# Position scores and logits of an attention kernel laid out with eight heads innermost

**Profile.** How to read it: one execution, slowest core, us unless ns; L and a number is a source line. 1 busy time by engine, 2 the same in 40 slices (tenths; PEclk the granted TensorE clock), 3 DMA queues, 4 the chain that set the end, 5 groups by cost and what they waited for, 6 DMA issues and landing times.

```text
span 435.3 us, 7461 instructions
## 1 busy us (share of the span) xinstructions
PE 363.4 (83%) x2617; PEld 295.3 (68%) x2626; DVE 322.4 (74%) x925; ACT 199.3 (46%) x335; POOL 119.7 (27%) x93
## 2 busy tenths in 40 slices
PE   7099999589959998868676379996999989999996
...
DVE  1548756558835889988779999999899688855534
...
PEclk9589999969979999988969598998899999999999
DMA  7700059967996469847900000000000000000000
GB/s 275 275 14 2 2 204 277 191 222 237 172 231 217 164 127 240 232 157 109 148 0 2 2 0 0 2 2 1 2 0 26 1 2 2 27 0 2 24 2 24
DMA packets 53618, 39.33 MB, mean 90 GB/s; under 512 B 36295, under 2 KB 46927, under 8 KB 53326
## 3 DMA queue, kind: packets, MB, share of 16 engines
...
...
## 4 chain that ended last, share of the span: by engine, by line
PE 55%; DVE 21%; DMA 9%; SPq 8%; issue 4%; ACT 1%; POOL 1%; DVEq 0%; ACTq 0%
PE ps L1340 12%; SPq L446 7%; PE ps L1213 6%; PE ps L1146 5%; DMA RS<-pos_scratch 4%; DVE y L883 3%; PE ps L1323 3%; PE ps L1197 3%; DMA outV<-in_wffn 3%; PE ps L1325 3%; PE ps L1324 3%; DVE mx L843 2%; PE ps L1174 2%; DVE RS L806 2%; PE ps L1050 1%
## 5 line engine op out<-in xcount | busy, mean ns | idle before, releaser
L1340 PE MATMUL ps<-RE 128*128 128x128 f32 x512 | 63.6, 280 | 0.6 <-DVE x L1014 0.6
L1340 PEld LDWEIGHTS ps<-RE 128*128 128x128 f32 x512 | 61.5, 195 | 2.9 <-issue 1.8
L505 POOL TENSOR_TENSOR RS<-RS,mx 128x1232 f32<-128x1232 f32 x16 | 35.9, 2256 | 92.1 <-DVE mx L843 92.1
L698 ACT ACTIVATE RE<-ps,RL 128x512 f32<-128x512 f32 x64 | 43.7, 688 | 34.9 <-PE ps L1325 34.1
L509 POOL TENSOR_TENSOR RS<-RS,fac 128x1232 f32<-128x1232 f32 x16 | 36.0, 2252 | 46.9 <-DVE fac L853 46.8
L1014 DVE SCALAR_TENSOR_TENSOR x<-ps,RL,x 128x128 f32<-128x128 f32 x128 | 35.9, 343 | 15.1 <-PE ps L1340 14.6
L806 DVE TENSOR_TENSOR RS<-ps,RS 128x512 f32<-128x512 f32 (+1 forms) x48 | 27.1, 581 | 26.2 <-DMA RS<-pos_scratch 12.7
L1174 PE MATMUL ps<-keyh,qTh 128*128 128x512 f32 (+1 forms) x48 | 25.7, 535 | 21.2 <-DVE RS L806 20.9
L1213 PE MATMUL ps<-outV,RT 128*128 128x128 f32 (+1 forms) x320 | 40.0, 281 | 0.6 <-DVE y L872 0.5
L1213 PEld LDWEIGHTS ps<-outV,RT 128*128 128x128 f32 (+1 forms) x320 | 38.6, 197 | 2.2 <-issue 1.4
L1146 PE MATMUL ps<-hr,hqs 64*128 64x108 f32 x512 | 36.7, 296 | 2.8 <-DVE RZ L795 2.2
...
## 6 DMA issues: line engine op xcount, KB each, us to landing
...
```

The lines of the kernel that those rows point to most:

```text
L505: nc.gpsimd.tensor_tensor(s_heads(t), s_heads(t), wide(mx, t), ALU.subtract).then_inc(sm_sub, 1)
L698: nc.scalar.activation(ehT[:, j % EHR, :], ps[:, e1_bank(g, k), :], ACT.Silu, bias=eb1[:, k:k + 1]).then_inc(eh_done, 1)
L1340: last = nc.tensor.matmul(ps[:, e2_bank(g, e), D * k:D * k + D], ehT[:, (2 * j + i) % EHR, P * k:P * k + P], ew2[:, 2 * e + i, :], start=( ...
```

**Timings so far.**

| What | us |
|---|---|
| median of three runs (lowest to highest) | 437.98 (437.8 to 439.62) |
| profiled execution | 437.06 |
| its span | 435.3 |
| TensorE matmul busy | 363.4 (83%) |
| VectorE busy | 322.4 (74%) |
| ScalarE busy | 199.3 (46%) |
| GpSimd busy | 119.7 (27%) |
| both softmax reductions, L843 and L848, 16 of each | 22.6 and 22.9 |
| copies of position scores out of PSUM, L595 (ScalarE) and L795 (VectorE) | 16.3 and 18.8 |

**Computes.**

```python
hq = (q @ Wq).reshape(Bq, Lq, D_K, N_HEADS)
hk = (k @ Wk).reshape(Bq, Lk, D_K, N_HEADS)
hv = (v @ Wv).reshape(Bq, Lk, D_V, N_HEADS)
attn = jnp.einsum('bidn,bjdn->bijn', hq, hk)
idx = Lq - 1 - jnp.arange(Lq)[:, None] + jnp.arange(Lk)[None, :]
b_full = jnp.einsum('bidn,jdn->bijn', hq, head_r)
attn = attn + jnp.take_along_axis(b_full, idx[None, :, :, None], axis=2)
attn = attn + jnp.einsum('bjdn,d->bjn', hk, ub_w)[:, None, :, :]
d_full = jnp.einsum('jdn,d->jn', head_r, vb_w)
attn = attn + d_full[idx][None]
attn = attn / jnp.sqrt(jnp.asarray(D_MODEL, attn.dtype))
attn = jnp.where(attn_mask[..., None], -INF, attn)
attn = jax.nn.softmax(attn, axis=2)
out = jnp.einsum('bijn,bjdn->bidn', attn, hv)
out = out * jax.nn.sigmoid(q @ head_w)[:, :, None, :]
```

**Patch.** The innermost index of position scores, logits, keys, key bias and value rows becomes the head within its unit of eight; a token's 77 x 8 scores of a unit are then one contiguous piece, also after the skew. The skewed read is one DMA for a group's four batches and one unit (32 in all, of pieces of 2464 bytes) in place of one DMA per batch for both units (64 in all, of pieces of 308 bytes), and each waits for one stored unit. The copies out of PSUM write, and the two reductions read, elements that are 32 bytes apart. The key bias is computed with context rows on partitions, in 32 products of 16 columns in place of 8 of 308, and reaches its rows through a DRAM scratch with three DMAs in place of twelve. All five engines get new orders of steps, of which the start of SyncE's and a part of TensorE's are shown.

```diff
 UROW = UH * WIN
+UNJ = UH * J
...
-ub0 v0.1 r0.0.0 r0.0.1 r0.0.2 r0.0.3 r0.1.0 r0.1.1 r0.1.2 ri0.0 r0.1.3 ri0.1 ri0.2 ri0.3 r1.0.0 r1.0.1 r1.0.2 v1.1 r1.0.3 r1.1.0 r1.1.1 v2.1 v3.1
-r1.1.2 r1.1.3 ri1.0 ri1.1 ri1.2 ri1.3 vi0 vi1 vi2 vi3 r2.0.0 r2.0.1 r2.0.2 r2.0.3 r2.1.0 r2.1.1 r2.1.2 r2.1.3 ri2.0 r3.0.0 ri2.1 r3.0.1 r3.0.2 r3.0.3
...
+ub0 r0.0.0 r0.0.1 r0.0.2 r0.0.3 ri0.0.0 ri0.0.1 ri0.0.2 ri0.0.3 r0.1.0 r0.1.1 r0.1.2 r0.1.3 ri0.1.0 ri0.1.1 ri0.1.2 v0.1 v1.1 ri0.1.3 r1.0.0 r1.0.1
+vi0 r1.0.2 r1.0.3 r1.1.0 v2.1 r1.1.1 v3.1 vi1 r1.1.2 vi2 vi3 ri1.0.0 r1.1.3 ri1.0.1 ri1.0.2 ri1.0.3 ri1.1.0 ri1.1.1 ri1.1.2 ri1.1.3 r2.0.0 r2.0.1
...
-h1.0.0 h1.0.1 v1.1 r1.0.0 r1.0.1 v2.0 r1.0.2 r1.0.3 qw0 h1.1.0 h1.1.1 v2.1 c0 r1.1.0 r1.1.1 c1 v3.0 r1.1.2 r1.1.3 v3.1 c2 h2.0.0 q3 c3 h2.0.1 pt0
-r2.0.0 r2.0.1 pu0 r2.0.2 r2.0.3 h2.1.0 h2.1.1 pt1 c4 r2.1.0 r2.1.1 c5 c6 pu1 pv0 pt2 pv1 pu2 r2.1.2 r2.1.3 pv2 h3.0.0 h3.0.1 c7 r3.0.0 pt3 pu3 r3.0.1
...
+j0 j1 j2 j3 j4 j5 j6 j7 j8 j9 j10 j11 j12 j13 j14 j15 j16 j17 j18 j19 j20 j21 j22 j23 qw0 q0 j24 j25 j26 j27 j28 j29 ub0 j30 j31 j32 j33 j34 j35 j36
+j37 j38 j39 j40 j41 j42 j43 j44 j45 j46 j47 h0.0.0 h0.0.1 v0.0 r0.0.0 r0.0.1 r0.0.2 q1 r0.0.3 h0.1.0 v0.1 h0.1.1 v1.0 r0.1.0 r0.1.1 v1.1 r0.1.2 r0.1.3
+q2 h1.0.0 h1.0.1 v2.0 r1.0.0 r1.0.1 r1.0.2 r1.0.3 h1.1.0 h1.1.1 c0 v2.1 r1.1.0 r1.1.1 v3.0 c1 r1.1.2 r1.1.3 v3.1 c2 q3 h2.0.0 c3 h2.0.1 pt0 r2.0.0 pu0
+r2.0.1 pv0 r2.0.2 r2.0.3 pt1 h2.1.0 pu1 c4 c5 pv1 pt2 h2.1.1 pu2 c6 pv2 r2.1.0 r2.1.1 c7 r2.1.2 pt3 r2.1.3 pu3 h3.0.0 h3.0.1 pv3 r3.0.0 pt4 r3.0.1 pu4
...
-        scratch = nc.dram_tensor("vo_scratch", [B, NH, J, D], F32, kind="Internal").ap()
+        scratch = nc.dram_tensor("vo_scratch", [B, UNITS, J, UH * D], F32, kind="Internal").ap()
+        udram = nc.dram_tensor("u_scratch", [SEL, NJ], BF16, kind="Internal").ap()
...
-            hi, lo = (a[:, :, J * n:J * n + J] for a in (kh, kl))
+            hi, lo = (a[:, :, UNJ * (n // UH):UNJ * (n // UH) + UNJ].rearrange("p b (j n) -> p b j n", n=UH)[:, :, :, n % UH] for a in (kh, kl))
...
-            return view(s_tile(t), J)
+            return s_tile(t).rearrange("p (u j n) -> p u j n", u=UNITS, n=UH)
+
+        def by_head(a):
+            return a.rearrange("p (u n) -> p u n", u=UNITS)
...
-            return (view(pos[:, k % SLOTS, :], WIN)[:, i::2, :], view(ps[:, pair_bank(("r", n), i), 0:UH // 2 * WIN], WIN))
+            return (pos[:, k % SLOTS, :].rearrange("p (w n) -> p n w", n=UH)[:, i::2, :], view(ps[:, pair_bank(("r", n), i), 0:UH // 2 * WIN], WIN))
...
+                    sp.wait_ge(u_done, 3)
+                    for u in range(UNITS):
+                        sp.dma_start(udram[:, UNJ * u:UNJ * u + UNJ].rearrange("r (j n) -> j r n", n=UH), uparts[0:J, :, UH * u:UH * u + UH]).then_inc(u_out, 16)
+                    sp.wait_ge(u_out, 16 * UNITS)
                     sp.wait_ge(in_mask, 16 * 3)
-                    for k in range(3):
-                        sp.wait_ge(u_done, k + 1)
-                        for b in range(B):
-                            r = J + B * k + b
-                            sp.dma_start(view(mov[r:r + 1, 0:NJ], J), uparts[0:NH, k, J * b:J * b + J]).then_inc(u_rows, 16)
+                    sp.dma_start(mov[J:MROWS, 0:NJ], udram).then_inc(u_rows, 16)
...
-                    sp.dma_start(scratch[b].rearrange("n j m -> j n m"), vo[0:J, b % 2, :, :]).then_inc(vo_out[b], 16)
+                    sp.dma_start(scratch[b].rearrange("u j m -> j u m"), vo[0:J, b % 2, :, :].rearrange("p (u n) m -> p u (n m)", u=UNITS)).then_inc(vo_out[b], 16)
...
-                    rows = scratch[b].rearrange("n j m -> (n j) m")
+                    rows = scratch[b].rearrange("u j (n m) -> (u j n) m", m=D)
...
-                    g, s = n
-                    for u in range(UNITS):
-                        k = units["r", (g, u, s)]
-                        sp.wait_ge(pos_out[k % SLOTS], 16 * (k // SLOTS + 1))
-                    if n == (0, 0):
+                    g, u, s = n
+                    k = units["r", n]
+                    sp.wait_ge(pos_out[k % SLOTS], 16 * (k // SLOTS + 1))
+                    if n == (0, 0, 0):
                         sp.wait_ge(wq_lo, 1)
-                    if n == (1, 0):
+                    if n == (1, 0, 0):
                         for b in range(B):
                             sp.wait_ge(vo_out[b], 16)
                     if g >= 2:
                         sp.wait_ge(pt_done, 3 * GT * (g - 1))
                     block = posd[NBLK * g + s]
-                    for b in range(B):
-                        skewed = bass.AP(block.tensor, block.offset + b * BLK * UNITS * UROW + BLK - 1, [[UNITS * UROW - 1, BLK], [WIN, NH], [1, J]])
-                        sp.dma_start(s_heads(GT * g + b)[BLK * s:BLK * s + BLK], skewed).then_inc(in_pos[g], 16)
+                    skewed = bass.AP(block.tensor, block.offset + u * UROW + (BLK - 1) * UH, [[UNITS * UROW - UH, BLK], [BLK * UNITS * UROW, B], [1, UNJ]])
+                    at = GT * g % RING * NJ
+                    sp.dma_start(view(RS[BLK * s:BLK * s + BLK, at:at + GT * NJ], NJ)[:, :, UNJ * u:UNJ * u + UNJ], skewed).then_inc(in_pos[g], 16)
...
-                    return a[:, t % SR, :].unsqueeze(2).to_broadcast([P, NH, J])
+                    return by_head(a[:, t % SR, :]).unsqueeze(2).to_broadcast([P, UNITS, J, UH])
...
+                    part = lambda k: uparts[0:J, B * k:B * k + B, :]
+                    rest = lambda k: view(urem[0:J, k, :], NH)
+                    nc.vector.tensor_copy(urem[0:J, 0, :], ps[0:J, 7, 0:B * NH]).then_inc(out7, 1)
                     dve.wait_ge(out7, use7["ub", 0] + 1)
-                    nc.vector.tensor_copy(uparts[0:NH, 0, :], urem[0:NH, 0, :]).then_inc(u_done, 1)
+                    nc.vector.tensor_copy(part(0), rest(0)).then_inc(u_done, 1)
                     dve.wait_ge(u_done, 1)
-                    link(nc.vector.tensor_tensor(urem[0:NH, 1, :], urem[0:NH, 0, :], uparts[0:NH, 0, :], ALU.subtract))
-                    nc.vector.tensor_copy(uparts[0:NH, 1, :], urem[0:NH, 1, :]).then_inc(u_done, 1)
+                    link(nc.vector.tensor_tensor(rest(1), rest(0), part(0), ALU.subtract))
+                    nc.vector.tensor_copy(part(1), rest(1)).then_inc(u_done, 1)
                     dve.wait_ge(u_done, 2)
-                    link(nc.vector.tensor_tensor(urem[0:NH, 0, :], urem[0:NH, 1, :], uparts[0:NH, 1, :], ALU.subtract))
-                    nc.vector.tensor_copy(uparts[0:NH, 2, :], urem[0:NH, 0, :]).then_inc(u_done, 1)
+                    link(nc.vector.tensor_tensor(rest(0), rest(1), part(1), ALU.subtract))
+                    nc.vector.tensor_copy(part(2), rest(0)).then_inc(u_done, 1)
...
-                    nc.vector.tensor_reduce(out=mx[:, t % SR, :], in_=s_heads(t), axis=AX.X, op=ALU.max).then_inc(sm_max, 1)
+                    nc.vector.tensor_reduce(out=by_head(mx[:, t % SR, :]), in_=s_heads(t).rearrange("p u j n -> p u n j"), axis=AX.X, op=ALU.max).then_inc(sm_max, 1)
...
-                    link(nc.vector.tensor_reduce(out=sm[:, r, :], in_=s_heads(t), axis=AX.X, op=ALU.add))
+                    link(nc.vector.tensor_reduce(out=by_head(sm[:, r, :]), in_=s_heads(t).rearrange("p u j n -> p u n j"), axis=AX.X, op=ALU.add))
...
-                    for g in range(PAIRS):
-                        last = nc.tensor.matmul(ps[0:NH, 7, 0:BJ], ubb[:, g, :], hkT[:, g, :], start=(g == 0), stop=(g == PAIRS - 1))
+                    for b in range(B):
+                        for g in range(PAIRS):
+                            last = nc.tensor.matmul(ps[0:J, 7, NH * b:NH * b + NH], hkT[:, g, J * b:J * b + J], ubb[:, g, :], start=(g == 0), stop=(g == PAIRS - 1))
...
-        diag[np.arange(J), J * n + np.arange(J)] = minus
+        diag[np.arange(J), UNJ * (n // UH) + UH * np.arange(J) + n % UH] = minus
```

More of the change, by code:

```diff
@@ L73 @@
     "sp": """
-ub0 v0.1 r0.0.0 r0.0.1 r0.0.2 r0.0.3 r0.1.0 r0.1.1 r0.1.2 ri0.0 r0.1.3 ri0.1 ri0.2 ri0.3 r1.0.0 r1.0.1 r1.0.2 v1.1 r1.0.3 r1.1.0 r1.1.1 v2.1 v3.1
-r1.1.2 r1.1.3 ri1.0 ri1.1 ri1.2 ri1.3 vi0 vi1 vi2 vi3 r2.0.0 r2.0.1 r2.0.2 r2.0.3 r2.1.0 r2.1.1 r2.1.2 r2.1.3 ri2.0 r3.0.0 ri2.1 r3.0.1 r3.0.2 r3.0.3
-ri2.2 ri2.3 r3.1.0 r3.1.1 r3.1.2 r3.1.3 ew0 ri3.0 late0 ri3.1 ri3.2 ri3.3
+ub0 r0.0.0 r0.0.1 r0.0.2 r0.0.3 ri0.0.0 ri0.0.1 ri0.0.2 ri0.0.3 r0.1.0 r0.1.1 r0.1.2 r0.1.3 ri0.1.0 ri0.1.1 ri0.1.2 v0.1 v1.1 ri0.1.3 r1.0.0 r1.0.1
@@ L77 @@
+vi0 r1.0.2 r1.0.3 r1.1.0 v2.1 r1.1.1 v3.1 vi1 r1.1.2 vi2 vi3 ri1.0.0 r1.1.3 ri1.0.1 ri1.0.2 ri1.0.3 ri1.1.0 ri1.1.1 ri1.1.2 ri1.1.3 r2.0.0 r2.0.1
+r2.0.2 r2.0.3 r2.1.0 r2.1.1 r2.1.2 r2.1.3 ri2.0.0 r3.0.0 r3.0.1 r3.0.2 ri2.0.1 r3.0.3 ri2.0.2 ri2.0.3 ri2.1.0 ri2.1.1 ri2.1.2 ri2.1.3 r3.1.0 r3.1.1
+r3.1.2 r3.1.3 ew0 late0 ri3.0.0 ri3.0.1 ri3.0.2 ri3.0.3 ri3.1.0 ri3.1.1 ri3.1.2 ri3.1.3
 """,
     "pool": """
-qs0 qs1 qs2 qs3 ws0 mx0 mx1 nm0 nm1 mx2 mx3 nm2 mx4 mx5 nm3 mx6 nm4 xb0 ya0 nm5 mx7 fs0 mx8 nm6 nm7 mx9 nm8 nm9 mx10 mx11 xb1 gs0 ya1 nm10 mx12 mx13
@@ L80 @@
```

(51 more changed lines are left out.)

41 lines of the change are left out of this document (20 added, 21 removed).

**Predicted.** TensorE and the DMA queue were taken to bound attention by turns, VectorE the part from 220 us. Sum: 438 - 11 + 4 = 431, less 1 or 2 us for an earlier last group: 430 us, range 419 to 442.

**Outcome.** The kernel now needs 1.0% more time.

The changed kernel took 443.82 us (median of 7 runs, 440.41 to 449.84) against 437.98 us before (7 runs); the ratio is 1.010, with an interval of 1.0053 to 1.0146. Medians here are over all executions and ratios leave disturbed ones out, so the two can differ a little.

A forecast was written before the change was run, and what follows sets the result against it.

The forecast's parts named there:

- The transfers bring 10 to 12 us: Attention stage, about 60 to 220 us: VectorE's three waits for the skewed read, 12.7 us, nearly go; 10 to 12 us off.
- The key bias costs 4 us more: First stage, TensorE on the chain: four times as many products, bound by weight loads, take twice the old 4.3 us.
- The step of 32 bytes is free: Softmax reductions reading 32 bytes apart cost nothing extra; copies writing with this step stay within a few per cent.
- The strongest way to a slower kernel: Reductions slowed 1.3 times by the step: 14 us more on VectorE, about 444 us; slower by over 0.5% given 0.19.
- An earlier last group: End of the kernel: the last group comes earlier, taking a further 1 or 2 us off the sum of 431 us.
- From 220 us on VectorE is the fullest engine: Second half: DMA engines idle, VectorE busy 55.5 of 60 us, so only its instructions count there, not the transfers.

**Why the prediction was wrong.**

The prediction was 430 us, 419 to 442, with a chance of 0.19 for slower by over 0.5%. The kernel took 443.82 us against 437.98 before (ratio 1.010, 1.0053 to 1.0146).

The main cause: the two softmax reductions read elements 32 bytes apart in SBUF, and VectorE takes 2.42 us for one in place of 1.42, 32 us in all. VectorE has more busy time than TensorE in every stretch of the changed kernel from 86 to 280 us (34.4 against 33.2 us from 110 to 150, 22.8 against 15.0 from 175 to 200), so most of this time shows in the kernel's. With these reductions alone reading neighbouring elements the kernel took 420.35 us, 23.5 us less, though GpSimd and the copies stayed slow.

Four kernels, with all other parts the same in each row and column, price the parts. All have the new transfers and the new key bias; the accesses are those of the reductions, the copies of position scores, the key copies and GpSimd's products, with the layout's steps or as they were before:

| | accesses as before | accesses with the steps |
|---|---|---|
| old orders | 425.80 us | 465.59 us |
| new orders | 410.65 us | 443.82 us (the change) |

From 438 us before, the transfers and key bias give -12, the steps +40 under the old orders, and the new orders then -22. In the other sequence the orders give -15 and the steps +33.

Point by point:

- *The transfers bring 10 to 12 us, since the waits for the skewed read go nearly.* Right in size. With old orders and old accesses the new transfers and key bias took 425.80 us, 12 us below the kernel before, and VectorE's wait for the read fell from 12.7 to 3.6 us in that kernel (4.0 in the changed one).
- *The key bias costs 4 us more, bound by weight loads.* Wrong in size: its 64 passes take 4.6 us of TensorE where 16 took 4.3, 0.3 us more, and 6.0 us at most in the kernels with other edits. A pass of 16 columns behind a 77-column weight load takes 4.6 / 64 = 72 ns, and the weight loads are busy for nearly as long, 4.5 us; the estimate had doubled the old total without a row for such a pass. What the key bias costs in the kernel's time wasn't separated from the transfers.
- *The step of 32 bytes is free.* This is the step that failed, and it decided the sign. The prediction said that no row showed what a step costs, and put the term at nothing for the reductions and at a few per cent at most for the copies. Measured: 1.70 times for a maximum (2419 against 1424 ns), 1.59 for VectorE's copy (955 against 602), 1.86 for ScalarE's (969 against 521). In place of nothing, all the steps together cost 33 us of the kernel's time under the new orders.
- *The strongest way to a slower kernel is a step that makes reductions 1.3 times as long, 14 us more and 444 us in all.* The mechanism was the one that occurred, and that the time came out at 444 us is luck, by cancelling: the steps cost 33 us, more than twice its 14, and the orders took the excess back.
- *An earlier last group gives 1 or 2 us.* Mis-sized: the orders give 15 us without the steps, 22 with them. Between the two kernels with the old accesses, which differ in the orders alone, TensorE's work in the first 30 us rose from 17.1 to 26.2 us, the first maximum starts at 82.1 us in place of 94.7, and the normalisation of the attention output (y at L883 before, L890 after) fell from 17.1 to 4.5 us, for the reason given below. VectorE's busy time fell by 9.3 us in all, from 320.9 to 311.6. How the 15 us divide among such parts wasn't tried.
- *From 220 us on VectorE is the fullest engine.* True to 280 us only, 55.5 against 43.4 us of 60. From 280 to 350 us of the kernel before TensorE was busy for 64.0 us and VectorE for 61.7.

That the added time didn't come from a late read is seen in VectorE's wait for it, 4.0 us in place of 12.7, and in the stretch from 200 to 220 us: the DMA share fell from 1.00 to 0.17 and VectorE was busy for 18.2 of 20 us. TensorE, busy for 15.0 of the 25 us ahead of that stretch, computed for 12.0 us in it at a granted clock of 0.67 of 2.4 GHz, so part of it ran at the level of 1.2 GHz. In the kernel before the same stretch had 1.00. What this clock cost by itself wasn't separated.

With the copies alone put back to neighbouring elements, ten executions took 436.4 to 447.3 us, median 444.9 against 443.8 for the change, so no gain is shown for them alone. Copies, keys and GpSimd's products put back on top of the reductions gave 420.35 - 410.65 = 9.7 us more, which wasn't divided among them. The variants with other accesses compute with other numbers; their time is read as that of the same instructions.
